# Experts' first layer computed with units in partitions and tokens in columns, its biases as per-partition operands

## The chip, the cores and the metric

The kernel runs on one core of one Trainium2 chip. The metric is the device time of one execution in microseconds, lower is better. The engines named below are TensorE (PE; its weight loads are PEld), VectorE (DVE), ScalarE (ACT), GpSimd (POOL) and SyncE (SP). Each has its own queue of instructions and its own sequencer, and they wait for one another by semaphores.

## The reference, cut to what matters

32 sequences of 128 steps and 128 features go through a GRU, a mixture of 12 experts with top-2 routing (besides a shared expert), a plain recurrent layer and a quantised feed-forward layer. The change touches the routed experts:

```python
logits = (xf @ Wr + br) / TAU
top_val, top_idx = jax.lax.top_k(logits, 2)
top_w = jax.nn.softmax(top_val, axis=-1)
h = jnp.einsum('nd,edh->enh', xf, We1) + be1[:, None, :]     # 128 -> 768 units
a, g = jnp.split(h, 2, axis=-1)
act = a * jax.nn.gelu(g, approximate=False)                  # 384 units
yE = jnp.einsum('enh,ehd->end', act, We2) + be2[:, None, :]  # 384 -> 128
```

The kernel computes this only for the two experts of each token.

## The kernel before, in words

Three stages follow one another. The first (to about 335 us) runs the GRU step by step, with the shared expert, the router and the splitting of the experts' weights in its shadow. There GpSimd scatters every token twice into a table in DRAM (`slots_in`), sorted by expert. The last stage (from about 546 us) gathers the experts' results and runs the second layer pair.

Between them stands the expert stage. The sorted rows form 75 tiles of 128 tokens (`N_SLOT_TILES`; the table of their experts has 76 entries, `N_TABLE`), each tile of one expert. VectorE works out the tiles' experts (`eid`, from `past` and `ends`) just ahead of the stage, and then the tokens' rows for the later gather (`hot`, `picked`, line 1391 and after). Per tile i:

- SyncE loads `xg`; TensorE turns it (`turn_in`, line 843) so that features are in partitions; ScalarE copies it as f16 (`xg_t`, high part, line 1070), VectorE writes what that leaves (low part, line 1436).
- TensorE multiplies (line 865): the turned tokens are the stationary operand and 384 columns of the expert's weights the moving one, three products (high x high, low x high, high x low) for the gate half (`eg_ps`) and three for the other half (`ea_ps`). After each three a matmul with `scale_row` adds the bias row (line 868). Weights and biases are kept 64 times too large (`W_SCALE`). Tokens are then in partitions, units in columns.
- ScalarE takes the GELU (`e_gl`, line 1085), VectorE the product with the other half (`e_act`, line 1448).
- Two tiles later TensorE turns `e_act` in three pieces (line 850), ScalarE copies them (`e_at`, line 1078), TensorE does the second layer (line 875, f32, each matmul recorded as two) and its bias (line 877), VectorE copies the result (`e_y`, line 1454), SyncE stores it.

The order is written out by hand. On TensorE, `expert(i, p, n)` issues the turns of tile i-2, the turn of tile i+1, the first layer of tile i, the second layer of tile i-2. `four_experts` writes four tiles out; 17 rounds of a loop and some tiles outside it run them. The expert's number is read into registers every second tile (`load_experts`, line 835), and every operand in the weights is addressed from such a register, as in line 865 and 866:

```python
pe.matmul(ps[p][:, 0:HR], xg_t[p][:, x_part, :],
          we1_p[:, ds(e * (2 * HR) + (at + w_part * W_LO), HR)], ...)
```

TensorE's sequencer works the addresses out with register operations (`ISA` and `REGISTER_ALU` in the order below, `FUSED_REGOPS` and `ALU_OP` in the trace) in the same queue as the matmuls.

## Time and profile before

| | us |
|---|---|
| median of 3 runs | 743.42 (743.41 to 744.4) |
| the profiled execution's own time | 739.54 |
| its span, first to last instruction | 737.7 |
| PE busy over the span | 638.8 (87%) |
| DVE, ACT, POOL busy | 487.2, 325.4, 252.5 |
| mean granted clock of TensorE | 0.81 of full speed |

The span is shorter than the execution's time by what lies around the instructions. Busy times are modelled ends for matmuls, which are pipelined, so the distance between the starts of two matmuls tells what one costs, not its duration. Register and branch instructions are not counted as busy; they have rows of their own under the line that they belong to, marked PEldq for TensorE's sequencer. A bracket behind a row names what the engine had waited for.

### The profile page before, as it was taken

To read this page: it belongs to the slowest core of one execution; us is meant where nothing else is said; L and a number is where in the kernel's file an instruction comes from. 1 tells how busy PE (TensorE), PEld (TensorE's weight loads), DVE (VectorE), ACT (ScalarE), POOL (GpSimd) and SP (SyncE) were. 2 spreads that over 40 slices of the span, in tenths; PEclk is the share of its full clock that TensorE was granted. 3 is DMA by queue.
4 is the path that set the end of the run, shared out by engine and by line. 5 is a ranking of instruction groups with operands and counts; after the bars stand their busy time and mean duration, and the time that the engine had idled before them with its cause. 6 is when DMAs were issued, how large, how long until landed. Compare 5 with 4: busy or idle time off the path is not lost.

```text
span 737.7 us, 20603 instructions
## 1 busy us (share of the span) xinstructions
PE 638.8 (87%) x5317; PEld 492.7 (67%) x5318; DVE 487.2 (66%) x2334; ACT 325.4 (44%) x1250; POOL 252.5 (34%) x589
## 2 busy tenths in 40 slices
PE   1899999999999999984999999999947788889853
PEld 1677676777677867752777777777736677678632
DVE  4677878777877777786644444444412488899976
ACT  1333333333333333331444444444412478888884
POOL 4144444444444444444000000000026666665221
PEclk9988989786878586685999999999985566875755
DMA  5800111101101110102111111111111112111000
GB/s 177 353 19 29 30 30 30 31 30 30 30 17 29 30 30 30 34 14 74 43 50 52 51 50 50 53 48 51 53 33 60 44 43 58 57 57 53 28 16 28
DMA packets 43393, 37.45 MB, mean 51 GB/s; under 512 B 7943, under 2 KB 39911, under 8 KB 42983
## 3 DMA queue, kind: packets, MB, share of 16 engines
q1 hardware_dynamic: 38400, 28.37, 12.6%
q0 software_dynamic: 4096, 8.40, 3.7%
q10 hardware_dynamic: 870, 0.40, 0.2%
q8 instruction: 10, 0.16, 0.1%
q14 instruction: 17, 0.13, 0.1%
HBM read 22.90 MB, written 12.06 MB: 47 GB/s over the span
## 4 chain that ended last, share of the span: by engine, by line
PE 68%; DVE 9%; issue 7%; ACT 6%; POOL 5%; DMA 2%; SPq 1%; ACTq 0%; DVEq 0%; POOLq 0%
PE bank L657 19%; PE bank L865 10%; PE bank L875 7%; PE bank L645 6%; PE bank L669 4%; PE bank L850 4%; PE bank L868 3%; POOL we_sb L590 3%; PE bank L949 3%; PE bank L673 2%; ACT g_r L1016 2%; PE bank L916 2%; DVE g_rh_p L1251 2%; DVE g_rh L1252 1%; PE bank L843 1%
## 5 line engine op out<-in xcount | busy, mean ns | idle before, releaser
L590 POOL DMA_INDIRECT we_sb<-slots_out,slot x64 | 66.2, 1034 | 227.7 <-DMA slots_out<-e_y 203.8
L865 PE MATMUL bank<-we_sb,xg_t 128*128 x450 | 99.4, 331 | 0.0
L1078 ACT ACTIVATE e_at<-bank 128x384 f32<-128x384 f32 x75 | 36.8, 490 | 103.5 <-PE bank L850 103.5
L657 PE MATMUL bank<-scale_row,ones_b 128*128 128x128 bf16 x342 | 80.7, 244 | 0.0
L949 PEld LDWEIGHTS bank<-r_t,rwh_sb 128*128 128x128 f32 x254 | 60.0, 278 | 29.3 <-ACT r_t L1164 24.3
L645 PE MATMUL bank<-xt_sb,gx 128*128 (+1 forms) x192 | 63.7, 429 | 12.7 <-DMA bias<-bias_p 12.7
L949 PE MATMUL bank<-r_t,rwh_sb 128*128 128x32 f32 x254 | 63.1, 338 | 12.7 <-ACT r_t L1164 12.0
L572 POOL DMA_INDIRECT slots_in<-h_tok,sent x64 | 65.5, 1024 | 18.8 <-issue 18.3
L669 PE MATMUL bank<-h,ws_sb 128*128 128x128 f32 x256 | 69.3, 361 | 0.0
L540 POOL TENSOR_SCALAR hot_q<-iota_e,tix 128x12 f32<-128x12 f32 x64 | 20.2, 324 | 142.9 <-DVE tix L1308 142.8
L657 PEld LDWEIGHTS bank<-g_rh_p,w_prod 128*128 128x128 f16 x384 | 30.6, 105 | 55.5 <-DVE g_rh_p L1251 25.2
L1022 ACT ACTIVATE g_c<-bank 128x32 f32<-128x32 f32 x128 | 25.2, 197 | 95.2 <-PE bank L657 95.2
L657 PE MATMUL bank<-g_rh_p,w_prod 128*128 128x32 f16 x384 | 53.2, 193 | 15.6 <-DVE g_rh L1252 5.9
L875 PEld LDWEIGHTS bank<-we_sb,e_at 128*128 128x128 f32 x450 | 59.9, 191 | 6.5 <-issue 1.8
L875 PE MATMUL bank<-we_sb,e_at 128*128 x450 | 62.5, 275 | 1.3 <-ACT e_at L1078 1.3
L1448 DVE SCALAR_TENSOR_TENSOR e_act<-bank,e_gl 128x384 f32<-128x384 f32 x75 | 41.8, 558 | 32.7 <-PE bank L868 32.7
L1436 DVE TENSOR_TENSOR xg_t<-bank,xg_t 128x128 f16<-128x128 f32 x75 | 21.8, 291 | 62.0 <-ACT xg_t L1070 62.0
L657 PE MATMUL bank<-g_e_p,w_new 128*128 128x32 f16 x669 | 58.7, 185 | 1.4
L1016 ACT ACTIVATE g_r<-bank 128x32 f32<-128x32 f32 x128 | 25.2, 197 | 78.5 <-PE bank L657 77.0
L865 PEld LDWEIGHTS bank<-we_sb,xg_t 128*128 128x128 f16 x450 | 43.2, 99 | 21.4 <-issue 1.4
L645 PEld LDWEIGHTS bank<-xt_sb,gx 128*128 128x128 f32 x192 | 42.3, 273 | 13.0 <-issue 12.3
L868 PE MATMUL bank<-bias,scale_row 128*128 x150 | 49.5, 330 | 0.0
(212 smaller groups left out, 1658.1 us busy)
## 6 DMA issues: line engine op xcount, KB each, us to landing
xg<-slots_in SPq DMA_DIRECT2D x75, 64.0 KB, 1.7
slots_out<-e_y SPq DMA_DIRECT2D x75, 64.0 KB, 1.6
e_gl<-in_we SPq DMA_DIRECT2D x32, 144.0 KB, 2.3
we_sb<-in_we SPq DMA_DIRECT2D x1, 2304.0 KB, 18.1
res<-in_x_tok SPq DMA_DIRECT2D x1, 2048.0 KB, 13.0
res<-x SPq DMA_DIRECT2D x16, 128.0 KB, 2.0
out<-o_sb SPq DMA_DIRECT2D x32, 64.0 KB, 1.6
xt_sb<-in_x_t SPq DMA_DIRECT2D x1, 1792.0 KB, 8.4
```

The source lines that it names most:

```text
L572: pool.indirect_dma_start(out=slots_in, out_offset=bass.IndirectOffsetOnAxis(ap=sent[:, k, j:j + 1], axis=0), in_=h_tok[:, j, :], in_offse ...
L590: pool.indirect_dma_start(out=y_got[:, k, 2 * m + p, :], out_offset=None, in_=slots_out, in_offset=bass.IndirectOffsetOnAxis(ap=slot[:, k, ...
L645: pe.matmul(gate_input(p, g), gx[:, g, :], xt_sb[:, ds(q * P, P)], start=(g != 2), stop=False, skip_group_check=True)
L657: return pe.matmul(dst, w, v, start=False, stop=False, skip_group_check=True)
L669: return pe.matmul(a_ps[:, part * P:(part + 1) * P], ws1_sb[:, part * P:(part + 1) * P], h2[p][:, :, :], start=(part == 0), stop=False, sk ...
L865: pe.matmul(ps[p][:, 0:HR], xg_t[p][:, x_part, :], we1_p[:, ds(e * (2 * HR) + (at + w_part * W_LO), HR)], start=(x_part == 0 and w_part == ...
L868: mm = pe.matmul(ps[p][:, 0:HR], scale_row[:, :], bias3[:, ds(e * (2 * HR) + (B1_AT + at), HR)], start=False, stop=True)
L875: pe.matmul(ey_ps[p][:, 0:D], e_at[p][:, c * P:(c + 1) * P], we2_sb[:, ds(e * HR + c * D, D)], start=(c == 0), stop=False)
L949: pe.matmul(rx_ps[p][:, s * BATCH:(s + 1) * BATCH], rwh_sb[:, :], prev, start=False, stop=False, skip_group_check=True).then_inc(r_done, 1)
L1016: act.activation(g_r[:, :], r_ps[p][:, z_cols(s)], ACT.Tanh, scale=0.5 / W_SCALE).then_inc(r_tanhed, 1)
L1078: act.activation(e_at[p][:, :], et_ps[:, 0:HR], ACT.Copy).then_inc(e_at_ready, 1)
L1448: dve.scalar_tensor_tensor(e_act[p][:, :], ea_ps[p][:, 0:HR], 1.0 / W_SCALE, e_gl[p][:, :], ALU.mult, ALU.mult).then_inc(e_act_ready, 1)
```

## The change

The first layer is computed the other way round. The expert's weights, 128 columns at a time, are the stationary operand, and the turned tokens (128 columns) the moving one. Units are then in partitions and tokens in columns, so `e_act` is itself the stationary operand of the second layer: the turns of `e_act` and the copy `e_at` are gone, and the second layer of tile i-2 is issued first in `expert`. Its bias now uses `scale_row`, and VectorE scales by 1/64 when it copies `e_y`.

A bias is now one number per partition. A table `be1_col` holds it for each tile: ahead of the stage TensorE spreads the tiles' experts over 12 partitions, VectorE compares them with the partition's number (`tile_hot`), TensorE multiplies the 12 bias rows with that, and VectorE writes the table. ScalarE adds the gate's bias inside the GELU, in three operations of 128 columns, and VectorE the other in the product, in three as well. The 72 bias rows of the first layer are no longer split and moved into `bias3` (24 rows remain of 96 at the start), and are loaded by a DMA of their own.

```diff
+            sp.dma_start(be1_sb[:, :], bias[0:FIRST_ROWS, :].rearrange("(e c) n -> e (c n)", c=E_ROWS)).then_inc(exp_in, 16)
...
-            pe.wait_ge(exp_in, 16)
+            pe.wait_ge(exp_in, 32)
             pe.wait_ge(w1_lo, QUADS)
             pe.wait_ge(eid_ready, 1)
 
+            pe.matmul(tile_ps[0:E, 0:N_TABLE], ones_f[0:1, 0:E], eid_m[:, :], start=True, stop=True).then_inc(eid_spread, 1)
+            pe.wait_ge(tile_hot_ready, 1)
+            for c in range(E_ROWS):
+                mm = pe.matmul(tile_ps[:, c * N_TABLE:(c + 1) * N_TABLE], be1_sb[:, c * P:(c + 1) * P], tile_hot[:, :],
+                               start=(c == 0), stop=(c == E_ROWS - 1), skip_group_check=True)
+            mm.then_inc(be1_done, 1)
...
             def expert(i, p, n):
 
                 if valid(i - 2, 0, N_SLOT_TILES):
-                    pe.wait_ge(e_act_ready, i - 1)
+                    e = expert_of(1 - n, p)
+                    pe.wait_ge(e_act_ready, 3 * (i - 1))
+                    if valid(i - 4, 0, N_SLOT_TILES):
+                        pe.wait_ge(e_y_ready, i - 3)
                     for c in range(3):
-                        mm = pe.transpose(et_ps[:, c * P:(c + 1) * P], e_act[p][:, c * P:(c + 1) * P], ident[:, :])
...
+                        pe.matmul(ey_ps[p][:, 0:D], e_act[p][:, c * P:(c + 1) * P],
+                                  we2_sb[:, ds(e * HR + c * D, D)], start=(c == 0), stop=False)
+                    pe.matmul(ey_ps[p][:, 0:D], scale_row[:, :], bias3[:, ds(e * D + B2_AT, D)], start=False,
+                              stop=True).then_inc(ey_done, 1)
...
                     for half, ps in enumerate((eg_ps, ea_ps)):
                         at = (1 - half) * HR
-                        for x_part, w_part in ((0, 0), (1, 0), (0, 1)):
-                            pe.matmul(ps[p][:, 0:HR], xg_t[p][:, x_part, :],
-                                      we1_p[:, ds(e * (2 * HR) + (at + w_part * W_LO), HR)],
-                                      start=(x_part == 0 and w_part == 0), stop=False)
-                        mm = pe.matmul(ps[p][:, 0:HR], scale_row[:, :], bias3[:, ds(e * (2 * HR) + (B1_AT + at), HR)],
-                                       start=False, stop=True)
+                        for c in range(3):
+                            for x_part, w_part in ((0, 0), (1, 0), (0, 1)):
+                                mm = pe.matmul(ps[p][:, c * P:(c + 1) * P],
+                                               we1_p[:, ds(e * (2 * HR) + (at + c * P + w_part * W_LO), P)],
+                                               xg_t[p][:, x_part, :], start=(c == 0 and x_part == 0 and w_part == 0),
+                                               stop=(c == 2 and w_part == 1), skip_group_check=True)
                         mm.then_inc(up_done, 1)
...
-                act.activation(e_at[p][:, :], et_ps[:, 0:HR], ACT.Copy).then_inc(e_at_ready, 1)
...
-                    act.activation(e_gl[p][:, :], eg_ps[p][:, 0:HR], ACT.Gelu,
-                                   scale=1.0 / W_SCALE).then_inc(e_gelu, 1)
+                    for c in range(3):
+                        act.activation(e_gl[p][:, c * P:(c + 1) * P], eg_ps[p][:, c * P:(c + 1) * P], ACT.Gelu,
+                                       scale=1.0 / W_SCALE, bias=be1_col[:, 3 + c, ds(i, 1)]).then_inc(e_gelu, 1)
...
+            dve.wait_ge(eid_spread, 1)
+            dve.tensor_scalar(tile_hot[:, :], tile_ps[0:E, 0:N_TABLE], iota_p[:, 0:1], None, ALU.is_equal)\
+               .then_inc(tile_hot_ready, 1)
...
+            dve.wait_ge(be1_done, 1)
+            for half, c in ((0, W_SCALE), (1, 1.0)):
+                dve.tensor_scalar(be1_col[:, 3 * half:3 * half + 3, :],
+                                  tile_ps[:, 3 * half * N_TABLE:(3 * half + 3) * N_TABLE]
+                                  .rearrange("q (c n) -> q c n", c=3), c, None, ALU.mult).then_inc(be1_ready, 1)
...
-                    dve.scalar_tensor_tensor(e_act[p][:, :], ea_ps[p][:, 0:HR], 1.0 / W_SCALE, e_gl[p][:, :], ALU.mult,
-                                             ALU.mult).then_inc(e_act_ready, 1)
+                    for c in range(3):
+                        dve.wait_ge(e_gelu, 3 * i + c + 1)
+                        dve.scalar_tensor_tensor(e_act[p][:, c * P:(c + 1) * P], ea_ps[p][:, c * P:(c + 1) * P],
+                                                 be1_col[:, c, ds(i, 1)], e_gl[p][:, c * P:(c + 1) * P], ALU.add,
+                                                 ALU.mult).then_inc(e_act_ready, 1)
```

TensorE's queue in the loop, first layer of one tile, before (x2 is two matmuls in a row; an `ISA` or `REGISTER_ALU` row is a register operation):

```order
L842 ISA
L843 MATMUL bank4<-head_w,xg0 128x128
L838 ISA
L865 MATMUL bank3<-we1_sb,xg_t1 128x384 x2
L865 ISA
L865 MATMUL bank3<-we1_sb,xg_t1 128x384
L868 REGISTER_ALU
L868 MATMUL bank3<-bias3,scale_row 128x384
L865 ISA
```

The gate half is three matmuls and a bias matmul, with three register operations from the first to the end of it. The same place after:

```order
L863 ISA
L864 MATMUL bank4<-head_w,xg0 128x128
L859 ISA
L889 MATMUL bank3<-xg_t1,we1_sb 128x128 x2
L889 ISA
L889 MATMUL bank3<-xg_t1,we1_sb 128x128
L889 ISA
L889 MATMUL bank3<-xg_t1,we1_sb 128x128 x2
L889 ISA
L889 MATMUL bank3<-xg_t1,we1_sb 128x128
L889 ISA
```

This pattern of two matmuls, operation, one matmul, operation repeats six times for the two halves of a tile. The loop of four tiles has 56 rows that are no matmul before and 83 after.

VectorE's queue from the experts' numbers (`eid`) to the first low part (`xg_t0`), before:

```order
L1382 CAST eid<-eid_m 1x76
L1321 TENSOR_TENSOR res<-res,bank6 128x128
L1385 TENSOR_TENSOR cnt<-ends,cnt 128x12
L1387 SCALAR_TENSOR_TENSOR shift<-cnt,region_at 128x12
L1391 TENSOR_TENSOR hot<-iota_e,top_i 128x384 x2
```

and after:

```order
L1394 CAST eid<-eid_m 1x76
L1333 TENSOR_TENSOR res<-res,bank6 128x128
L1397 TENSOR_SCALAR tile_hot<-bank5,iota_p 12x76
L1400 TENSOR_TENSOR cnt<-ends,cnt 128x12
L1402 SCALAR_TENSOR_TENSOR shift<-cnt,region_at 128x12
L1407 TENSOR_SCALAR be1_col<-bank5 128x228 x2
L1412 TENSOR_TENSOR hot<-iota_e,top_i 128x384 x2
```

The comparison and the two operations that write the table now stand ahead of `hot` and of all that follows it up to the first `xg_t`; the latter two wait for TensorE's six matmuls.

## Rows read from the trace of the kernel before

**Rows 1.** stretches: from:to, length; busy us of PE, PEld, DVE, ACT, POOL; clock; DMA

```profile
100.00:300.00 200.00, 192.76 (x1982) 146.23 (x1982) 152.84 (x1070) 67.87 (x364) 91.20 (x286) 0.76 0.10 28
347.80:352.30 4.50, 4.50 (x16) 2.21 (x16) 1.82 (x4) 1.18 (x4) 0.00 (x0) 0.50 0.10 29
352.40:541.00 188.60, 185.05 (x1393) 146.05 (x1390) 86.78 (x232) 84.27 (x220) 0.00 (x0) 1.00 0.17 50
```

**Rows 2.** waits by engine, 352 to 541 us: total us, times, longest

```profile
PE bank L850 <- issue: 3.2, 16, 0.2
```

**Rows 3.** timeline of TensorE's matmuls, one tile: start us, us, what

```profile
442.84 0.50 PE L850 MATMUL bank<-head_w,e_act 128*128 128x128 f32 x3
443.18 0.27 PE L843 MATMUL bank<-head_w,xg 128*128 128x128 f32 x1
443.28 0.65 PE L865 MATMUL bank<-we_sb,xg_t 128*128 x3
...
444.58 0.83 PE L875 MATMUL bank<-we_sb,e_at 128*128 x6
...
445.25 0.22 PE L877 MATMUL bank<-bias,ones_b 128*128 x1
445.31 0.50 PE L850 MATMUL bank<-head_w,e_act 128*128 128x128 f32 x3
```

**Rows 4.** lines' sequencer operations: ns min/median/max, first and last start us

```profile
L854 PEldq ALU_OP  x1: 32/32/32, 436.6 to 436.6; - x1
L842 PEldq FUSED_REGOPS  x1: 42/42/42, 436.7 to 436.7; - x1
L838 PEldq FUSED_REGOPS  x1: 68/68/68, 436.9 to 436.9; - x1
L838 PEldq MOVE  x1: 29/29/29, 437.6 to 437.6; - x1
L865 PEldq FUSED_REGOPS  x3: 42/46/46, 437.0 to 437.4; - x3
L868 PEldq ALU_OP  x2: 32/32/32, 437.1 to 437.5; - x2
...
L835 PEldq TENSOR_LOAD <-eid x1: 540/540/540, 434.3 to 434.3; - x1
L854 PEldq ALU_OP  x1: 32/32/32, 434.9 to 434.9; - x1
...
L894 PEldq COMPARE_BRANCH  x1: 207/207/207, 439.9 to 439.9; - x1
L894 PEldq FUSED_REGOPS  x1: 55/55/55, 440.2 to 440.2; - x1
...
L894 PEldq COMPARE_BRANCH  x17: 76/208/224, 367.7 to 532.7; - x17
```

**Rows 5.** timeline of TensorE, last stage, 128-column matmuls in a row

```profile
643.78 0.62 PE L931 MATMUL bank<-w_q,q_t 128*128 128x128 bf16 x8 [0.89 <-DVE o_sb L1542]
```

**Rows 6.** instruction groups: busy us, mean ns of one, idle before

```profile
L1048 ACT ACTIVATE s_gl<-bank,bs_col 128x128 f32<-128x128 f32 x64 | 20.0, 363 | 9.5 <-PE bank L669 7.4
...
L1315 DVE SCALAR_TENSOR_TENSOR s_act<-bank,bs_col,s_gl 128x128 f32<-128x128 f32 x64 | 19.2, 343 | 0.9 <-ACT s_gl L1048 0.9
```

**Rows 7.** timeline of VectorE at the expert stage's start

```profile
342.88 0.30 DVE L1382 CAST eid<-eid_m 1x76 int32<-1x76 f32 x1
...
343.47 1.02 DVE L1391 TENSOR_TENSOR hot<-iota_e,top_i 128x384 bf16<-128x384 f32 x2
...
345.84 0.22 DVE L1404 COPY step<-w_mean 128x2 f32<-128x2 f32 x2
...
347.25 0.29 DVE L1436 TENSOR_TENSOR xg_t<-bank,xg_t 128x128 f16<-128x128 f32 x1 [1.19 <-ACT xg_t L1070]
```

**Rows 8.** chain that ended last, end of the expert stage: start us, us

```profile
541.34 0.93 PE bank L875 x6
...
543.33 0.93 PE bank L875 x6
```

More of the change, by code:

```diff
@@ L46 @@
 N_ROWS = E * REGION + P
-B1_AT, B2_AT = 0, E * 2 * HR
+E_ROWS = 2 * HR // P
+FIRST_ROWS = E * E_ROWS
+B2_AT = 0
 BS1_AT = B2_AT + E * D
@@ L53 @@
 N_BIAS = BG_AT + 3 * P
-BIAS_ROWS = N_BIAS // P
+KEPT_ROWS = N_BIAS // P
+BIAS_ROWS = FIRST_ROWS + KEPT_ROWS
 BX_AT, RB_AT, BP_AT = N_BIAS, N_BIAS + P, N_BIAS + 2 * P
-ROWS = BIAS_ROWS + 3
+ROWS = KEPT_ROWS + 3
 W_SCALE = 64.0
@@ L205, in build @@
         e_act = [sb(f"e_act{p}", [P, HR]) for p in range(2)]
-        e_at = [sb(f"e_at{p}", [P, HR]) for p in range(2)]
+        be1_sb = sb("be1_sb", [E, 2 * HR])
+        iota_p = sb("iota_p", [E, 1])
+        tile_hot = sb("tile_hot", [E, N_TABLE])
+        be1_col = sb("be1_col", [P, E_ROWS, N_TABLE])
         e_y = [sb(f"e_y{p}", [P, D]) for p in range(2)]
@@ L318, in build @@
         e_act_ready = sem("e_act_ready")
-        eT_done = sem("eT_done")
-        e_at_ready = sem("e_at_ready")
+        eid_spread = sem("eid_spread")
+        tile_hot_ready = sem("tile_hot_ready")
+        be1_done = sem("be1_done")
+        be1_ready = sem("be1_ready")
         ey_done = sem("ey_done")
@@ L404, in _ @@
             sp.dma_start(xt_sb[:, 0:first], x_t[:, 0:first]).then_inc(gru_in, 16)
-            sp.dma_start(bias_in[0:BIAS_ROWS, :], bias).then_inc(bias_loaded, 16)
+            sp.dma_start(bias_in[0:KEPT_ROWS, :], bias[FIRST_ROWS:BIAS_ROWS, :]).then_inc(bias_loaded, 16)
             sp.dma_start(wp_sb[:, :], gru_wp).then_inc(gru_in, 16)
@@ L411, in _ @@
             sp.dma_start(head_w[:, P:P + E], wr).then_inc(ffn_in, 16)
-            sp.dma_start(br_row[:, :], bias[BR_AT // P:BR_AT // P + 1, 0:E].to_broadcast([P, E])).then_inc(ffn_in, 16)
+            sp.dma_start(br_row[:, :], bias[FIRST_ROWS + BR_AT // P:FIRST_ROWS + BR_AT // P + 1, 0:E]
+                         .to_broadcast([P, E])).then_inc(ffn_in, 16)
             for c in range(4):
-                sp.dma_start(bs1_col[:, c:c + 1], bias[BS1_AT // P + c:BS1_AT // P + c + 1, :].rearrange("r n -> n r"))\
-                  .then_inc(ffn_in, 16)
+                row = FIRST_ROWS + BS1_AT // P + c
+                sp.dma_start(bs1_col[:, c:c + 1], bias[row:row + 1, :].rearrange("r n -> n r")).then_inc(ffn_in, 16)
             sp.wait_ge(bias_split, 3)
@@ L525, in _ @@
             pool.memset(acc[:, :], 0.0).then_inc(acc_ready, 1)
+            pool.iota(iota_p[:, :], [[0, 1]], base=0, channel_multiplier=1,
+                      allow_small_or_imprecise_dtypes=True).then_inc(consts, 1)
             pool.memset(minus_half[:, :], -0.5).then_inc(consts, 1)
@@ L598, in _ @@
             pool.wait_ge(l1_in, 16 * 10)
-            pool.wait_ge(consts, 14)
+            pool.wait_ge(consts, 15)
             pool.wait_ge(ln_init, 3)
@@ L628, in _ @@
         def _(pe):
-            pe.wait_ge(consts, 11)
+            pe.wait_ge(consts, 12)
             pe.wait_ge(gru_in, 16 * 3)
@@ L863, in expert @@
                         at = (1 - half) * HR
-                        for x_part, w_part in ((0, 0), (1, 0), (0, 1)):
-                            pe.matmul(ps[p][:, 0:HR], xg_t[p][:, x_part, :],
-                                      we1_p[:, ds(e * (2 * HR) + (at + w_part * W_LO), HR)],
-                                      start=(x_part == 0 and w_part == 0), stop=False)
-                        mm = pe.matmul(ps[p][:, 0:HR], scale_row[:, :], bias3[:, ds(e * (2 * HR) + (B1_AT + at), HR)],
-                                       start=False, stop=True)
-                        mm.then_inc(up_done, 1)
-                if valid(i - 2, 0, N_SLOT_TILES):
-                    e = expert_of(1 - n, p)
-                    pe.wait_ge(e_at_ready, i - 1)
-                    for c in range(3):
-                        pe.matmul(ey_ps[p][:, 0:D], e_at[p][:, c * P:(c + 1) * P],
-                                  we2_sb[:, ds(e * HR + c * D, D)], start=(c == 0), stop=False)
-                    pe.matmul(ey_ps[p][:, 0:D], ones_b[:, :], bias3[:, ds(e * D + B2_AT, D)], start=False,
-                              stop=True).then_inc(ey_done, 1)
+                        for c in range(3):
[4 more added lines that the diff above has]
+                                               stop=(c == 2 and w_part == 1), skip_group_check=True)
+                        mm.then_inc(up_done, 1)
             def four_experts(i):
@@ L1328, in _ @@
             dve.wait_ge(h0_in, 32)
-            dve.wait_ge(consts, 11)
+            dve.wait_ge(consts, 12)
             dve.tensor_copy(h_prev_p[:, 0, :], h_prev[:, :]).then_inc(hp_hi, 1)
@@ L1453, in expert @@
                         dve.wait_ge(e_y_out[p], 16 * (k - 1))
-                    dve.tensor_copy(e_y[p][:, :], ey_ps[p][:, 0:D]).then_inc(e_y_ready, 1)
+                    dve.tensor_scalar(e_y[p][:, :], ey_ps[p][:, 0:D], 1.0 / W_SCALE, None, ALU.mult).then_inc(e_y_ready, 1)
             low_part(0, 0)
```

23 lines of the change are left out of this document (7 added, 16 removed).

## The prediction, made before the changed kernel ran

> **What bounds the kernel now.** I read the busy table by stretch first [rows 1]. The stage that the change rewrites, the 75 expert tiles from 347.8 to 544.3 us, is TensorE's: from 352.4 to 541 us it is busy 185.05 of 188.60 us at a granted clock of 1.00 (2.4 GHz), VectorE 86.78, ScalarE 84.27. Then the waits [rows 2]: TensorE misses only 3.2 us there, in 16 waits of 0.2 us, and none of them is for data: "issue" means that its own sequencer was late. Third the timeline [rows 3]: a tile is 442.84 to 445.31, 2.47 us, with nothing idle. Its parts, start to start: three turns of e_act 0.34, the turn of xg 0.10, eight matmuls of 384 columns from 443.28 to 444.58, 0.163 each, the second layer and its bias 0.73 (six half passes of f32 at 0.112, then 0.06).
>
> Last the sequencer, which the busy table leaves out [rows 4]. Beside the matmuls it runs register operations that form the addresses of the expert's weights, loads the expert numbers every second tile, and branches every fourth. From 436.6 to 437.6 nine register operations start, eight gaps in 1.0 us, 0.123 to 0.125 each, although each lasts only 29 to 68 ns. Between two of them stand one or two matmuls, and the step is the same for either. So a register operation costs the sequencer about 0.123 us and matmuls next to nothing; without a matmul between I take 0.10, its own 0.04 and the 0.06 that the load of 0.54 leaves until the next start. A load costs 0.6 (434.3 to 434.9), a branch 0.27 (439.9 to 440.2). The loop's branch comes 17 times from 367.7 to 532.7: 165.0/16 = 10.31 us for four tiles, 2.578 for one. By the order the loop of before has 56 such rows: 2 loads, a branch, 53 register operations, so 53 x 0.123 + 2 x 0.6 + 0.27 = 8.0 us per four tiles, 2.0 per tile, against 2.47 of matmuls. That is why the sequencer is seen only in 16 short waits, behind the branch.
>
> **The change, part by part.** The array's share shrinks. Eight matmuls of 384 columns (1.30 us) become 18 of 128, each with weights of its own. Eight matmuls of that kind stand in the last stage at the high clock: 0.62 us for the group, less the 0.22 that one lasts (the bias matmul of rows 3), is 0.40 over seven steps, 0.057 each [rows 5]. 18 x 0.057 = 1.03 us. The three turns go (0.34). Left: 1.03 + 0.73 + 0.10 = 1.86 us per tile, 0.61 less, which over 75 tiles would be 46 us. The Trainium skill ("TensorE: Matmul & The Clock Gate", Back-to-back issue gap) gives about 81 ns for a 128-column matmul in a stream of load and matmul pairs; this trace has 57 ns, and the measurement decides. By 81 ns the array's tile would be 2.29 us.
>
> The sequencer's share grows, and here I expect the bound. Rows that had one address for 384 columns now have one per 128. The changed loop has 83 rows that are no matmul: 2 loads, a branch, 80 register operations (44 of them in the first layer, where 20 stood). Twelve of the 80 have no matmul behind them and cost 0.10. 80 x 0.123 - 12 x 0.023 = 9.6 us; with 2 x 0.6 + 0.27 it is 11.1 us per four tiles, **2.77 us per tile**, more than the array's 1.86 and more than the 2.578 of before. The kinds may differ (29 to 68 ns), which is +-0.08. (2.77 - 2.578) x 75 = +14.4 us. The seven tiles outside the loop have no branch in either kernel; that cancels.
>
> Who else might be late at 2.77 us: ScalarE loses the e_at copy and does three GELUs with a bias operand at 0.36 [rows 6] and a copy of xg, which I take at VectorE's 0.29 for the same tile, 1.4 us. VectorE does three products at 0.34 and two operations of 128 columns at 0.29 [rows 7], 1.6 us, and with register operations for the bias column and three waits some 2.0 (my estimate). e_act of tile i is then ready about 1.6 us after its first layer, and its reader, the second layer, starts a whole tile later, 2.77; the xg_t that TensorE wants next is written 1.3 us ahead. Both hide, and would still hide at 2.1. SyncE's loads have two tiles as before.
>
> Start of the stage. The one-hot product enters VectorE's queue ahead of work that xg_t stands behind [rows 7]. Now: the expert numbers are cast at 342.88 to 343.18, the routing work runs from 343.47 to 346.06, and VectorE idles until low part 0 at 347.25. After: a matmul spreads the numbers (about 0.5), VectorE compares (0.2) and does two short operations, then TensorE does six f32 matmuls of 76 columns, 12 passes. A pass of this trace with 128 columns takes 0.112 at the high clock, so twice that at the low one: 1.3 to 2.7 us, I take 1.8, nearest to 76 columns at the low clock. Table finished about 346.2, scaled by two operations (0.4 each) at 347.0; then the 2.6 us of routing work; low part 0 at 349.6 instead of 347.25 [rows 7]. **+2.3 us** (1.8 to 3.2). The idle 1.2 us in front of low part 0 covered what it could.
>
> Cold start: before spends 4.5 us from 347.8 at a clock of 0.50 [rows 1] and loses half of it, 2.2. After, the low clock makes the array's tile 18 x 0.107 (128 columns at 1.2 GHz) and twice 0.83, 3.6 us against the sequencer's 2.77, so the same stretch loses 1.0: **-1.0** (-1.5 to +1: the clock may rise later). End: before, the last two tiles go through turn, ScalarE's copy and second layer with nothing beside them, the second layers at 541.34 and 543.33, 2.0 apart where the work itself is 0.93 [rows 8]. After, e_act is itself the operand and the turn and the copy are gone, which is 1.1 us for each of the two, against products in three pieces, 3 x 0.34 instead of one, and address steps. I count **-0.7** (-2.2 to 0).
>
> The rest I cost at nothing: SyncE's additional be1 load (0.4 us of issue, on a queue that waits for VectorE most of the time), an iota on GpSimd before 12 us, while TensorE still waits for the moved biases; three times 24 instead of 96 bias rows split and moved (the issue of six transfers remains; -0.3 to 0); e_y scaled instead of copied.
>
> Sum: 14.4 + 2.3 - 1.0 - 0.7 = **+15.0 us**. The profiled execution took 739.54 us (737.7 span and 1.8 around it), so 754.5; the median of the runs is 743.42, so **758.4**. Own range of this case 751 to 766: 0.08 x 75 = 6 on the tile, 2 on the edges.
>
> **Rivals.**
> 1. *Array-bound, faster.* The address operations would overlap with short matmuls better than [rows 4] shows, and the tile is what array and VectorE allow, 2.0 us: (2.0 - 2.578) x 75 + 2 = -41, 702 us. For it: the diff removes matmul time alone. Against: the step of 0.123 does not move with what stands between. By the skill's 81 ns this case would give 2.29 x 75, or 724 us. Chance 0.08.
> 2. *Half hidden.* A step of 0.11 instead of 0.123: 80 x 0.11 + 1.5 = 10.3 us per four tiles, no change of the tile, and +1 from start and end; down to 0.10, -15 us. Chance 0.06, half of it within or below no change.
> 3. *Clock lost, slower still.* TensorE would wait a third of each tile. If the granted clock then fell for half of the stage, tiles there are 3.6 us: (3.6 - 2.77) x 37 = +31 more, 789 us. It decides from the point where the array at the low clock needs more than 2.77. For it: the recurrent stage, where TensorE waits several times per step, has 0.76 on average [rows 1]. Against: matmuls here are denser. Chance 0.08.
> 4. *Every matmul costs the sequencer time.* The change has 23 matmuls a tile instead of 16. The same page (Wait — 56ns, not 53.3ns?) has the sequencer spend about 62 ns on each matmul when it decodes them in software. In rows: if a matmul added even half a step, 0.06, the step with two matmuls would be 0.06 longer than with one, and it is not; the tile would be 2.77 + 23 x 0.06 = 4.15 us, 860 us. By the page's figure the time is the same; the trace disagrees. Chance 0.01.
>
> **Chances.** Forecast 0.77, rivals 0.08, 0.06, 0.08, 0.01. About 0.2% (1.5 us) can be told from no change. Faster: 0.08 + 0.02 + 0.01 for errors of several terms at once = 0.11. Same: 0.02. Slower: 0.87. For 8 in 10 the range leaves out the array-bound case and most of the clock case: 746 to 772.
>
> **What the profile would show.** Right: in the stage TensorE idles "on issue" between first-layer matmuls, its busy share falls to about 0.7 to 0.8 at a clock of 1.00; the loop's branch steps by about 11.1 us; 44 address operations 0.123 apart; waits of VectorE for the first layer grow. First e_act about 2.3 us later in the stage than before. Wrong: a branch step under 10.3 us (steps cheaper), first-layer matmuls 57 ns apart throughout (array-bound), a clock below 0.9 in the stage, or TensorE waiting for e_act or xg_t (VectorE's chain bound it).

## The result, and the profile after

The changed kernel takes 771.39 us (median of four runs, 768.07 to 777.29), the kernel before 743.41 us (741.43 to 744.4, four runs). The ratio is 1.0376, with a 95% interval of 1.0315 to 1.0436: slower by 3.8%. The prediction was 758.4 us and a range of 746 to 772: the time lies 0.6 us inside that range, and outside the narrower 751 to 766 that the sum was given. Two of the changed kernel's four executions took 768 to 769 us and two 774 and 777, so the median, halfway between the pairs, is 2.5 us above that of the later timing (768.9). The profiled execution took 768.94 us, 29.4 us more than the one of before, and all of the readings below are from that pair.

The page of the changed kernel, its span and its busy times (busy us, share of the span, instructions):

```profile
span 767.1 us, 22888 instructions
PE 631.1 (82%) x5852; PEld 506.2 (66%) x5857; DVE 501.6 (65%) x2487; ACT 325.6 (42%) x1325; POOL 251.4 (33%) x590
```

TensorE has 535 more matmuls and yet is less busy than before. By stretches (from:to, length; busy us of PE, PEld, DVE, ACT, POOL; clock; DMA share; GB/s), the recurrent stage and the expert stage:

```profile
100.00:300.00 200.00, 192.79 (x1975) 146.34 (x1974) 152.06 (x1067) 67.37 (x361) 90.27 (x280) 0.76 0.10 28
354.00:560.00 206.00, 168.38 (x1838) 147.81 (x1837) 99.35 (x366) 82.04 (x283) 0.00 (x0) 0.99 0.15 44
```

The first row is that of before to a tenth [rows 1]. The second is another stage than before: 168.38 of 206 us busy, 82%, where it was 185.05 of 188.60, at nearly the same clock (0.99 and 1.00). What TensorE's idle time ended on there (total us, times, longest, 352 to 560 us):

```profile
PEld bank L874 <- issue: 46.6, 68, 1.4
PE bank L874 <- DVE e_act L1470: 32.6, 33, 1.2
```

Where 3.2 us of waiting stood before [rows 2], some 35 us stand now. The two rows describe much the same gaps, those ahead of the second layer (L874), once for the weight loads and once for the matmuls, and they disagree on the cause: one says TensorE's own sequencer, the other VectorE's e_act. The experiments decide between them. The loop's branch and what else the sequencer does (ns min/median/max, first and last start us):

```profile
L909 PEldq COMPARE_BRANCH  x17: 76/207/237, 374.5 to 561.8; - x17
L856 PEldq TENSOR_LOAD <-eid x32: 535/539/554, 373.8 to 555.5; - x32
L872 PEldq EVENT_SEMAPHORE  x33: 51/51/51, 371.2 to 558.7; - x33
L863 PEldq EVENT_SEMAPHORE  x16: 51/51/51, 381.3 to 556.9; - x16
```

17 branches lie 16 loops apart: (561.8 - 374.5)/16 = 11.71 us for four tiles, 2.93 for one; before it was 10.31 and 2.578 [rows 4]. Within one tile, the address operations of the first layer in the stretch from 440.14 to 441.52 us, and TensorE's timeline of the same tile:

```profile
L889 PEldq FUSED_REGOPS  x11: 42/46/46, 440.1 to 441.4; - x11
```

```profile
440.30 1.43 PE L889 MATMUL bank<-xg_t,we_sb 128*128 128x128 f16 x18
441.83 0.93 PE L874 MATMUL bank<-we_sb,e_act 128*128 x6
```

Eleven operations start within 1.25 us, 0.125 apart. The 18 matmuls take 1.43 us; less the 0.22 of the last, 17 steps in 1.21 are 0.071 each, more than the 0.057 of [rows 5], because each address must come first.

The start of the stage, VectorE's timeline, and the six products on TensorE:

```profile
345.26 0.31 DVE L1394 CAST eid<-eid_m 1x76 int32<-1x76 f32 x1
346.16 0.28 DVE L1397 TENSOR_SCALAR tile_hot<-bank,iota_p 12x76 f32<-12x76 f32 x1 [0.52 <-PE bank L843]
...
349.37 0.70 DVE L1407 TENSOR_SCALAR be_col<-bank 128x228 f32<-128x228 f32 x2 [2.64 <-PE bank L846]
349.98 1.02 DVE L1412 TENSOR_TENSOR hot<-iota_e,top_i 128x384 bf16<-128x384 f32 x2
...
352.63 0.29 DVE L1457 TENSOR_TENSOR xg_t<-bank,xg_t 128x128 f16<-128x128 f32 x1
```

```profile
346.50 2.84 PE L846 MATMUL bank<-tile_hot,be_sb 12*128 12x76 f32 x12 [0.38 <-DVE tile_hot L1397]
```

From the cast to low part 0 it is 7.37 us now, 4.37 before [rows 7]. And the end of the stage on TensorE:

```profile
570.04 0.93 PE L874 MATMUL bank<-we_sb,e_act 128*128 x6
571.31 0.93 PE L874 MATMUL bank<-we_sb,e_act 128*128 x6 [0.28 <-DVE e_y L1477]
```

The last two second layers are 1.27 us apart, 1.99 before [rows 8]. So the 29.4 us stand thus: the cast comes at 345.26 and not at 342.88, +2.4; the start of the stage +3.0; from low part 0 to the last second layer 352.63 to 571.31 against 347.25 to 543.33, +22.6; all that follows +1.4.

### The profile page after: what moved, and what is told of

Its sections match the earlier page's. It is cut to its first block, busy times and chain, and to the rows that moved or that the text cites. A ratio compares the mean times of both kernels' runs of the same rounds, so it can differ in the third digit from the quotient of the medians.

```text
span 767.1 us, 22888 instructions
## 1 busy us (share of the span) xinstructions
PE 631.1 (82%) x5852; PEld 506.2 (66%) x5857; DVE 501.6 (65%) x2487; ACT 325.6 (42%) x1325; POOL 251.4 (33%) x590
## 4 chain that ended last, share of the span: by engine, by line
PE 63%; DVE 14%; issue 9%; ACT 5%; POOL 4%; DMA 2%; DVEq 1%; SPq 1%; ACTq 0%; POOLq 0%
PE bank L671 19%; PE bank L889 12%; PE bank L874 9%; PE bank L659 6%; PE bank L683 5%; POOL we_sb L604 3%; DVE e_act L1470 2%; PE bank L687 2%; PE bank L964 2%; ACT g_r L1031 2%; PE bank L931 2%; DVE g_rh_p L1263 1%; DVE xt_sb L1600 1%; PE bank L864 1%; PE bank L663 1%
## 5 line engine op out<-in xcount | busy, mean ns | idle before, releaser
L1470 DVE SCALAR_TENSOR_TENSOR e_act<-bank,be_col,e_gl 128x128 f32<-128x128 f32 x225 | 65.0, 344 | 67.3 <-ACT e_gl L1096 53.0
L889 PE MATMUL bank<-xg_t,we_sb 128*128 128x128 f16 x1350 | 108.6, 225 | 0.0
L874 PE MATMUL bank<-we_sb,e_act 128*128 x450 | 70.2, 293 | 39.8 <-DVE e_act L1470 34.4
L889 PEld LDWEIGHTS bank<-xg_t,we_sb 128*128 x1350 | 95.3, 99 | 11.4 <-issue 0.4
L874 PEld LDWEIGHTS bank<-we_sb,e_act 128*128 128x128 f32 x450 | 56.4, 192 | 49.6 <-issue 49.5
L1096 ACT ACTIVATE e_gl<-bank,be_col 128x128 f32<-128x128 f32 x225 | 66.2, 365 | 27.0 <-PE bank L889 27.0
L659 PE MATMUL bank<-xt_sb,gx 128*128 (+1 forms) x192 | 67.0, 448 | 12.9 <-DMA bias<-bias_p 12.9
L1085 ACT ACTIVATE xg_t<-bank 128x128 f16<-128x128 f32 x75 | 20.8, 277 | 103.8 <-PE bank L864 103.8
L659 PEld LDWEIGHTS bank<-xt_sb,gx 128*128 128x128 f32 x192 | 44.6, 287 | 13.2 <-issue 12.5
```

The costliest lines, as they stand in the source:

```text
L659: pe.matmul(gate_input(p, g), gx[:, g, :], xt_sb[:, ds(q * P, P)], start=(g != 2), stop=False, skip_group_check=True)
L874: pe.matmul(ey_ps[p][:, 0:D], e_act[p][:, c * P:(c + 1) * P], we2_sb[:, ds(e * HR + c * D, D)], start=(c == 0), stop=False)
L889: mm = pe.matmul(ps[p][:, c * P:(c + 1) * P], we1_p[:, ds(e * (2 * HR) + (at + c * P + w_part * W_LO), P)], xg_t[p][:, x_part, :], start=( ...
L1096: act.activation(e_gl[p][:, c * P:(c + 1) * P], eg_ps[p][:, c * P:(c + 1) * P], ACT.Gelu, scale=1.0 / W_SCALE, bias=be1_col[:, 3 + c, ds(i ...
L1470: dve.scalar_tensor_tensor(e_act[p][:, c * P:(c + 1) * P], ea_ps[p][:, c * P:(c + 1) * P], be1_col[:, c, ds(i, 1)], e_gl[p][:, c * P:(c + ...
```

## The experiments

The theory: TensorE's sequencer sets the pace of the changed stage, since each register operation that forms a weight address costs it about 0.124 us whatever stands between. The rivals: VectorE and ScalarE set it by e_act (the second row of waits above), or the short matmuls cost more on the array than 0.057 us. Each experiment is an edit of the changed kernel unless it says otherwise. Beside the first four kernels the kernel before took 743.21 us on the same chip, in one execution.

**First-layer addresses constant.**

```
-                    e = expert_of(n, p)
+                    e = 2 * n + p
                     for half, ps in enumerate((eg_ps, ea_ps)):
```

> The changed kernel with the first layer's expert number replaced by a constant (2n+p), so that its weights are addressed without register operations; the second layer keeps its own, the loads of the expert numbers and the loop stay. It leaves out that a tile gets its own expert's first-layer weights. Theory (TensorE's sequencer, busy with register operations, sets the stage): 48 register operations of 0.124 us go from each four tiles, 11.71 - 5.95 = 5.8 us of sequencer time, below what the array needs (18 matmuls at 0.056 us, the second layer and the transposition, about 1.9 us a tile), so a tile falls from 2.93 to 1.9 to 2.2 us and the kernel by 50 to 70 us, to 700 to 720. Rival 1 (the waits for e_act in the profile, 32.6 us, are real: VectorE and ScalarE set the pace): under 5 us. Rival 2 (short matmuls cost 81 ns each): the tile stays over 2.4 us, 735 or more.

Measured: 717.67 us, 51 less than the profiled execution with addresses. The loop's branch, and the busy row of 100 us in the middle of the stage:

```profile
L909 PEldq COMPARE_BRANCH  x17: 76/208/228, 370.8 to 510.1; - x17
400.00:500.00 100.00, 93.35 (x1202) 87.45 (x1200) 61.57 (x232) 53.60 (x186) 0.00 (x0) 1.00 0.21 60
```

8.71 us for four tiles, 2.18 for one, with the same matmuls, the same e_act in three pieces and the same GELUs. Both rivals fall: the pace of VectorE was at least a quarter faster than what the stage used, and the array does 18 short matmuls, the second layer and the turn in under 2.18. No wait of TensorE for e_act is left in the stage. What ends TensorE's waits now is the next thing in line, the gather of the rows:

```profile
PEld bank L864 <- DMA xg<-slots_in: 10.5, 17, 1.3
PEld bank L874 <- issue: 6.9, 16, 0.5
```

**The suspected cost made larger.** The expert number is taken twice, so six addresses of a tile are formed twice.

```
-                    e = expert_of(n, p)
+                    e, e2 = expert_of(n, p), expert_of(n, p)
...
-  we1_p[:, ds(e * (2 * HR) + (at + c * P + w_part * W_LO), P)],
+  we1_p[:, ds((e2 if x_part else e) * (2 * HR) + (at + c * P + w_part * W_LO), P)],
```

> The changed kernel with the expert number taken twice per tile, once for the matmuls of the high part of the token vectors and once for those of the low part, so that six addresses per tile are worked out twice; same matmuls, same result. Theory: six more register operations at 0.124 us in each of 68 tiles, +50.6 us, 815 to 825, and the loop of four tiles goes from 11.7 to 14.7 us. If the sequencer is only partly what bounds the stage, clearly less than +40; if the array or VectorE bounds it, under +10.

Measured: 835.75 us, more than expected, and the loop says why it must be read from its own stretch:

```profile
L909 PEldq COMPARE_BRANCH  x17: 83/215/221, 388.2 to 626.1; - x17
```

```
+   slab = [we1_p[:, ds(e * (2 * HR) + (at + c * P + w * W_LO), P)] for w in range(2)]
+   for w in range(2):
+       pe.lower_ap(slab[w], for_matmul_weights=True)
    for x_part, w_part in ((0, 0), (1, 0), (0, 1)):
-       mm = pe.matmul(..., we1_p[:, ds(...)], xg_t[p][:, x_part, :], ...)
+       mm = pe.matmul(..., slab[w_part], xg_t[p][:, x_part, :], ...)
```

The second layer's four addresses are formed in the same way.

> The changed kernel with its addresses worked out two at a time: the high and the low weight address of a column block stand next to each other, ahead of their three matmuls, so that they become one register instruction of six steps (68 ns by the widest one in the trace) in place of two of three steps (46 ns); the second layer's four addresses become two such instructions. Nothing else differs, same result. Theory: 16 register instructions of a tile become 9, each about 0.145 us apart, so the sequencer needs some 7.5 us per four tiles in place of 11.7 and the array's 1.9 to 2.1 us a tile becomes the bound: 700 to 725 us, faster than the kernel before. If the cost goes by the steps and not by the instructions: no change, 765 to 775. VectorE-bound: no change.

Measured: 735.04 us, over the 700 to 725 expected. Timed again, over more executions:

> The kernel with paired addresses once more, now timed in rounds: 732 to 740 us in median, ratio to the kernel before 0.985 to 0.995.

Measured: 734.8 us in median, ratio 0.9865 (0.984 to 0.989) to the kernel before. So the change turns from 3.8% slower to 1.3% faster, with not one matmul, transfer or vector operation altered. The address operations in 100 us and the branch:

```profile
L893 PEldq FUSED_REGOPS  x246: 42/74/79, 400.0 to 499.9; - x123
L914 PEldq COMPARE_BRANCH  x17: 76/208/238, 371.7 to 527.0; - x17
```

A six-step instruction lasts 74 to 79 ns where three steps last 46, so most of what one costs is paid per instruction. But (527.0 - 371.7)/16 is 9.71 us, not the 7.5 to 8.4 that I had expected. Part of that is in the count itself: the 58 sequencer rows of a loop in the trace, each with its own duration and at most 0.078 us behind it, come to 8.7 us (my estimate). TensorE's timeline over the end of the loop's body shows what is left:

```profile
447.73 0.33 PE L864 MATMUL bank<-head_w,xg 128*128 128x128 f32 x1
447.96 1.18 PE L895 MATMUL bank<-xg_t,we_sb 128*128 128x128 f16 x18
450.34 0.48 PE L877 MATMUL bank<-we_sb,e_act 128*128 x2 [1.20 <-DVE e_act L1475]
```

The 18 matmuls run 0.056 apart now. After them the array stands for 1.20 us, while the sequencer loads two expert numbers (0.54), branches and forms the next addresses. The row blames e_act; the e_act that this second layer reads is two tiles old.

**The same packing in the kernel before** (high, low and bias address of a half together, the second layer's four together).

> The kernel before with its addresses packed in the same way: high, low and bias address of a half ahead of its four matmuls, the second layer's four ahead of its own; same result. In the kernel before the sequencer stood waiting in 31 of 165 us of the loop, for e_at. Theory: its stage is bound by the chain turn - copy - second layer together with what the sequencer has ahead of it, so shorter address work gives little: 0 to -10 us, 733 to 743. If the sequencer bounded the kernel before too, ten instructions a tile becoming six would give 4 x 0.124 x 68 = 34 us.

Measured: 744.6 us against 743.21, no difference, and the same loop of 10.31 us:

```profile
L900 PEldq COMPARE_BRANCH  x17: 76/207/240, 369.6 to 534.6; - x17
```

**No address arithmetic in the kernel before** (constant expert numbers in both layers, so no loads either).

> The kernel before with constant expert numbers for both layers: no address arithmetic in the loop and no loads of expert numbers; it leaves out that a tile gets its own expert's weights. Theory: pairing its addresses changed nothing (744.6 against 743.2 us), so what bounds a tile of the kernel before is the chain from e_act over the transpositions, ScalarE's copy e_at and the second layer, and little goes even now: 725 to 743 us. If the sequencer did bound it, 11 register instructions of 0.124 us and 0.3 us of loads a tile would give up to 0.9 us a tile off: 690 or less where the array allows.

Measured: 735.84 us against a median of 743.85; the time is inside what I expected, the reason that I gave is not right:

```profile
L894 PEldq COMPARE_BRANCH  x17: 76/208/237, 369.0 to 526.9; - x17
400.00:500.00 100.00, 100.00 (x772) 80.57 (x771) 46.15 (x122) 46.81 (x123) 0.00 (x0) 1.00 0.19 53
```

TensorE is busy for 100 of 100 us at 9.87 us per four tiles. The kernel before is bound by its array, not by the chain over e_at, and its addresses and its loads together cost it 0.44 us per four tiles; as packing the addresses moved nothing, most of that is likely the loads', which no run separates. The old arrangement ends at 2.47 us a tile even with addresses for nothing; the new one goes to 2.18.

**The changed kernel again, unaltered.**

> The changed kernel as it is. All theories: within the runs seen so far, 768 to 777 us, with the loop of four tiles at 11.7 us on the sequencer whatever the total; the spread between its executions should lie in the recurrent stage, whose clock moves (it ended between 342.9 and 353.1 us in the six profiles so far), not in the experts' stage.

Measured: 768.9 us in median (767.68 to 777.99), ratio 1.040 (1.032 to 1.048). The loop is 11.71 us again ((561.6 - 374.2)/16). Of the longest execution there is no profile, so whether its extra 9 us lie in the recurrent stage is not shown.

**One load of six numbers, and be1_col later.** Two edits, each read from its own stretch.

```
-                pe.load(e_regs[n], eid[0:1, ds(i, 2)])
+                pe.load(e_regs, eid[0:1, ds(i - 2, 6)])      # once per four tiles
```
and on VectorE the two be1_col operations moved from behind `shift` to just ahead of `low_part(0, 0)`.

> The changed kernel with two edits in different stretches, each read from its own stretch. First, TensorE takes six expert numbers with one load per four tiles in place of two numbers with each of two loads. Second, VectorE makes be1_col after the one-hot and step work of the slots, just ahead of the low part of tile 0, so that TensorE's six f32 products run beside that work. Same result. Theory: the loop falls from 11.7 us by one load of 0.54 + 0.06 us to about 11.1 (a little less if a load costs by the number), so the stage is 10 us shorter; from the eid cast to the first low part 7.4 us fall to 4.6 to 5.4 (the products are 2.6 us and one VectorE pass of 1.4 us stays). Rival for the start: the products themselves stand in the way of the first transposition: 6.5 or more. Rival for the loop (VectorE or the array sets it): 11.7.

Measured: 775.2 us. The start is as expected. VectorE's timeline:

```profile
346.80 0.31 DVE L1398 CAST eid<-eid_m 1x76 int32<-1x76 f32 x1
...
348.19 1.02 DVE L1411 TENSOR_TENSOR hot<-iota_e,top_i 128x384 bf16<-128x384 f32 x2
...
350.92 0.70 DVE L1480 TENSOR_SCALAR be_col<-bank 128x228 f32<-128x228 f32 x2
351.63 0.29 DVE L1456 TENSOR_TENSOR xg_t<-bank,xg_t 128x128 f16<-128x128 f32 x1
```

4.83 us from the cast to low part 0 instead of 7.37: the products are hidden behind `hot` and `picked`. The load was wrong in sign:

```profile
L861 PEldq TENSOR_LOAD <-eid x18: 1464/1470/1579, 361.0 to 566.6; - x18
L913 PEldq COMPARE_BRANCH  x17: 83/215/231, 374.7 to 568.2; - x17
```

Six numbers cost 1.47 us, two cost 0.54: about 0.25 per number, and two loads of two would be 1.08. The loop grew to 12.09 us. The Trainium skill ("DMA: Bandwidth & Descriptors", Latency and other measured facts) names a floor of about 600 ns for such a load and says that the compiler unrolls four times to spread it. The load of one number below took 0.30 us, so no such floor shows here. The Trainium skill ("Runtime: NRT & Kernel Launch", Instruction fetch mechanics) prices register loads at about 200 ns for each register. These traces agree with that kind of price, at 0.25 us and out of on-chip memory.

**A row number taken ahead of its wait** (with paired addresses).

```
-                    sp.wait_ge(xgT_done, i + 1)
-                    load_slots(start_of(i + 2), p)
+                    row = start_of(i + 2)
+                    sp.wait_ge(xgT_done, i + 1)
+                    load_slots(row, p)
```

> The kernel with paired addresses (735.0 us, 9.67 us per four tiles) with one line moved on the queue that gathers a tile's rows: it takes the row number ahead of its wait for the transposition that frees the buffer, not after it. Theory: with the sequencer no longer the bound, the third thing in line is the gather, whose transposition waited in the trace until the rows had landed (447.73 us, for 0.3 us); 0.5 us less between the freed buffer and the issue takes these waits away, 9.67 to 9.3 to 9.5 us per four tiles, 728 to 734 us. Rival (the loads of the expert numbers alone leave the array idle): no change.

Measured: 735.8 us against 735.04, no change: the rival. The gather is near the bound at this pace but does not set it.

**All together, the first try.**

> All together on the changed kernel: paired addresses, second-layer addresses ahead of their wait, one load of six expert numbers per four tiles, row numbers ahead of their wait on the gathering queue, be1_col late. Same result. Theory: array time of 1.9 to 2.0 us a tile plus one idle stretch of about 0.7 us per four tiles (load and branch): 8.3 to 8.8 us per four tiles against 10.3 in the kernel before, 75 tiles, so 28 to 37 us less than before's stage less the 0.5 us of the start: 708 to 720 us in median. If the address arithmetic were not what held the changed kernel back, it would not come below the kernel before.

Measured: 762.29 us in median, ratio 1.032 (1.023 to 1.042; the plain ratio of the medians is 1.026), slower than the kernel before and far off what I expected (four executions, 756.14 to 773.17; the profiled one is the shortest). Its load, its branch, and the busy row of 100 us in the stage:

```profile
L862 PEldq TENSOR_LOAD <-eid x17: 1476/1503/1607, 367.6 to 549.0; - x17
L919 PEldq COMPARE_BRANCH  x17: 76/208/238, 369.4 to 550.7; - x17
400.00:500.00 100.00, 79.52 (x894) 75.08 (x891) 44.79 (x171) 39.64 (x137) 0.00 (x0) 0.88 0.16 45
```

(550.7 - 369.4)/16 = 11.33 us, 1.62 more than with paired addresses alone. The load of six explains 0.42 as such. The trace shows two things more. Once per loop the array stands still for some 2.2 us, longer than the 1.20 with two numbers per load. And the granted clock is 0.88 here, where it is 1.00 with paired addresses alone: it falls to the low level in short stretches again and again, and the second layer that starts at 402.61 us, behind an idle 2.15 us, takes 1.62 us in place of 0.93. The load of six without the other edits has 0.90 in the same stretch. How much of the 1.62 us each of these is, and what the second layer's addresses ahead of its wait add, was not separated and stays open.

**The numbers one at a time** (with paired addresses and the later be1_col).

```
+                if valid(i + 1, 0, N_SLOT_TILES):          # behind the tile's 18 matmuls
+                    load_expert(n if p == 0 else 1 - n, 1 - p, i + 1)
```

> Paired addresses, be1_col made late, and the expert numbers loaded one at a time: each tile's number by a load of its own behind the 18 matmuls of the tile ahead of it, in place of two loads of two numbers per four tiles. Same result. The load of six took 1.50 us and those of two 0.54, so a load is priced by its numbers, about 0.26 us each, and what counts is where it stands: in the trace of the paired kernel the array stood idle 1.4 us at each end of the loop's body (load of two, then branch) and 0.4 us at the load in its middle. Theory: a single load of 0.27 us hides behind queued matmuls, the end of the body costs 0.3 to 0.9 us less, the middle 0.4 less, 9.67 falls to 8.6 to 9.2 us per four tiles and the start by the 2.3 us seen; together 712 to 725 us. Rival (now the gather of the rows or the chain over e_act sets the pace): the loop stays over 9.4 us, 729 or more.

Measured: 726.91 us in median, ratio 0.978 (0.975 to 0.981). Of 735 to 727, 2.5 us are the start. The loop is (520.7 - 368.9)/16 = 9.49 us, over the 9.4 that I had set for the rival, though the time is just under the 729. Both lie outside what the theory gave (8.6 to 9.2 us, 712 to 725):

```profile
L913 PEldq COMPARE_BRANCH  x17: 76/208/241, 368.9 to 520.7; - x17
PEld bank L877 <- issue: 29.8, 68, 1.0
```

The load still shows: the weight loads ahead of the second layer wait on "issue" 68 times, once a tile, 0.44 us each. The array itself is idle for less than that, 11 of 100 us (0.26 us a tile; 400 to 500 us). That the queue is nearly empty behind 18 short matmuls is how I read it; the next run tests it.

**The same load where the queue is full.** It stands behind the second layer's matmuls (0.7 us of f32 work), ahead of the turn of xg.

> Against the kernel with single loads (726.9 us, 9.47 us per four tiles) only the place of each load differs: it stands right behind the second layer's four matmuls, where the array has 0.7 us of f32 work queued, and no longer behind the first layer's 18 short ones. Same result. In the trace with single loads the array stood idle ahead of the second layer 68 times, 29.8 us in all, 0.44 us a tile. Theory: these waits mostly go (to under 0.15 us a tile), a tile falls from 2.37 to 2.05 to 2.25 us, the kernel by 9 to 24 us, to 703 to 718. Rival (the sequencer's sum counts, wherever a load stands, since it is the bound of a tile by itself; or the gather of rows takes its place): less than 4 us.

Measured: 719.78 us in median, ratio 0.968 (0.966 to 0.971).

```profile
L856 PEldq TENSOR_LOAD <-eid x65: 297/304/442, 369.9 to 514.5; - x65
L913 PEldq COMPARE_BRANCH  x17: 76/208/231, 366.8 to 511.8; - x17
PEld bank L877 <- issue: 22.9, 69, 0.9
```

9.06 us for four tiles, 2.27 for one. The direction is right, and every size misses: 7.1 us came off and not 9 to 24, the time is over the 703 to 718, the tile over the 2.05 to 2.25, and the waits of the weight loads are still 0.33 us a tile and not under 0.15 (the array is idle 6.8 of 100 us, 0.15 a tile). The rival explains what is left: the 58 sequencer rows of a loop, counted as above, come to 8.9 of the 9.06 us (my estimate), so the sequencer is still about the bound. TensorE's timeline, two tiles in the loop:

```profile
440.23 0.93 PE L877 MATMUL bank<-we_sb,e_act 128*128 x6 [0.47 <-issue]
...
441.17 1.17 PE L897 MATMUL bank<-xg_t,we_sb 128*128 128x128 f16 x18
442.33 0.93 PE L877 MATMUL bank<-we_sb,e_act 128*128 x6
...
443.26 1.17 PE L897 MATMUL bank<-xg_t,we_sb 128*128 128x128 f16 x18
```

Second layer to second layer, 440.23 to 442.33, is 2.10 us without a gap; the 0.47 at the first row is the branch's. This kernel is 24 us faster than the kernel before and about 50 faster than the changed one.

## Why the prediction was right or wrong

**The sign and the bound.** Right: the array's share shrank, the sequencer's grew, and the sequencer became the bound. With constant first-layer addresses 51 us go, with 24 more operations per loop 3.16 us come in each loop, with packed ones 34 go, and in the kernel before the same packing moves nothing.

**Where the lateness shows.** I had expected TensorE to idle "on issue" between first-layer matmuls. It doesn't: that wait is 0.2 us in all. There the late addresses show only as matmuls 0.071 apart and not 0.056, which overlap and so count as busy, and the idle time stands ahead of the second layer. That is likely also why the busy share fell only to 0.82 and not to 0.7 to 0.8.

**The tile, 2.77 us.** This is the term that was mis-sized: it measured 2.93 [the branch row], (11.71 - 10.31)/4 x 75 = +26.2 us where +14.4 were counted. Of the 0.6 us per four tiles, 0.3 is a kind of row that I had not counted at all: a wait that stands in the sequencer as an operation of its own. The changed kernel has three of them per loop (L872 33 times and L863 16 times in 16 loops), 51 ns each and 0.106 to 0.126 to the next start; the kernel before has none. I had counted from the order, which lists 83 such rows, and the trace has 86 (56 and 60 in the kernel before, where four moves were missing). Some 0.1 is the step, about 0.125 and not 0.123 over 68 operations. The last 0.2 is spread over single gaps that are 30 to 45 ns longer, which I can't assign. The case's own range allowed 0.08 us on a tile for steps of another length and nothing for rows missing from the count; the miss is 0.16.

**The array.** Right that it would not bind: 18 matmuls at 0.056 once the addresses keep up (1.17 us less 0.22, over 17). The Trainium skill ("TensorE: Matmul & The Clock Gate", Back-to-back issue gap) has about 81 ns for 128 columns in such a stream; the traces do not agree, with 0.056 at full supply and 0.071 where addresses slow it down.

**Who else might be late.** VectorE and ScalarE were given 2.1 us of room, and the run at 2.18 us a tile bears that out. The row that names e_act for 32.6 us was a misattribution.

**The start, +2.3.** It measured +3.0, inside the 1.8 to 3.2. The passes of 76 columns took 2.84 us for twelve, 0.21 for one from start to start at the low clock: they cost about what 128 columns cost there (twice the 0.112 of the high clock). I had chosen 1.8 as "nearest to 76 columns", and the upper bound of 2.7 was nearly right.

**Cold start and end, together -1.7.** From low part 0 to the last second layer it is +22.6, so start and end of the stage gave 3.6 us back, just within the bounds (-3.7 at most). The branch rows split it. Up to the first branch, 8 tiles in, the changed kernel takes 1.4 us more than the kernel before, where 8 x 0.35 = 2.8 were due: the start gave -1.4 (forecast -1.0). From the last branch on, 3 tiles, it takes 1.1 us less, where 1.05 more were due: the end gave -2.2 (forecast -0.7), of which the closer second layers are 0.72.

**Not forecast.** The cast came 2.4 us later. That is most likely not the change's. The kernel before with packed addresses, which does nothing else in the recurrent stage, has it at the same place:

```profile
344.93 0.31 DVE L1388 CAST eid<-eid_m 1x76 int32<-1x76 f32 x1
```

I take it for the spread of the recurrent stage between executions; of the kernel before there is one profile only. The +1.4 us behind the expert stage I can't assign.

**Clock.** The rival of a lost clock did not come: 0.99 in the stage, although TensorE was idle for 18% of it. It is not out of reach in this stage, though: where the array stood still for 2.2 us once per loop, the clock was 0.88 ("All together").

**Sum.** 14.4 + 2.3 - 1.7 = 15.0 was forecast. The same terms measure 26.2 + 3.0 - 3.6 = 25.6, and 3.8 lie outside them. So the bound and the sign were worked out, and that the time fell into the range by 0.6 us is in part luck: the tile's term came out at nearly twice its size, and the edges happened to give 1.9 us more back than forecast.

## What to carry to other kernels

Before work is cut into smaller matmuls with addresses of their own, count the sequencer's rows of a loop, in a trace if there is one (register operations, loads by the number, waits that stand alone, the branch) and set the sum beside the array's: here 11.1 us against 7.4 for four tiles, by the prediction's own count, and 11.7 measured. Then spend less per address rather than giving up the cut: put address operations next to each other so that they fuse, load one number where the array has long work queued, and the same change goes from 3.8% slower to 3.2% faster. And a wait that the profile puts down to another engine is tested by taking the suspected operation away; reading it off is not enough.

## What the runs showed of the hardware that I had not expected

A register load is priced by its numbers: 0.30 us for one, 0.54 for two, 1.47 to 1.50 for six.

A register instruction is priced mostly by itself: three steps 46 ns, six steps 74 to 79 ns, and some 0.08 us to the next in either case where a matmul stands between (0.124 and 0.152 us from start to start).

A granted clock of 1.00 over a long stretch can be a misreading. The recurrent stage, 100 to 300 us, in three executions whose instructions are the same there: paired addresses, paired addresses when timed again, and doubled operations. The first row of each is the busy row with the clock, the second an f32 matmul group (count, busy us, mean ns of one).

```profile
100.00:300.00 200.00, 193.68 (x1961) 148.61 (x1960) 151.48 (x1063) 66.93 (x360) 90.16 (x280) 0.74 0.09 28
L683 PE MATMUL bank<-h,ws_sb 128*128 128x128 f32 x160 | 44.2, 365 | 0.0
```

```profile
100.00:300.00 200.00, 200.00 (x1925) 171.06 (x1925) 147.89 (x1041) 64.45 (x353) 87.19 (x272) 1.00 0.09 27
L683 PE MATMUL bank<-h,ws_sb 128*128 128x128 f32 x160 | 62.0, 491 | 0.0
```

```profile
100.00:300.00 200.00, 200.00 (x1925) 171.07 (x1926) 148.12 (x1041) 64.72 (x354) 87.40 (x272) 0.50 0.09 27
L683 PE MATMUL bank<-h,ws_sb 128*128 128x128 f32 x160 | 62.0, 491 | 0.0
```

The second shows 1.00 and the third 0.50, and their matmuls last the same 491 ns, where a mix of the two levels (0.74) has 365; an f32 matmul of this size has 275 in the expert stage at the high level. So the second ran at the low level and its column was not right. It costs 8 us: the cast of the expert numbers came at 353.33 us there and at 345.22 in the first. So a small edit has to be read from its own stretch, and a clock column is checked against how long matmuls of one shape last.
